# Graph network kernel: one operand of VectorE's compares and of the spline pass' product moved to PSUM

## What was changed

The ramp is copied once into PSUM (PIOTA), and both compares read it there. In the spline passes VectorE copies each group's coefficients from SBUF to PSUM (PCOEF, 60 elements on each partition, one group ahead), and the wide product reads them there; the load of the next coefficients then waits for that copy and no longer for the product. To free PSUM bank 1 some results of TensorE move to other banks. The other operand of each compare and product, and the output, stay in SBUF.

```diff
         WIN, ROW = bank(0, SUM0_W), bank(6, P)
-        HIDP = bank(1, CT * HID)
-        TB = {"n0": 2, "n1": 2, "n2": 2, "n3": 2, "n4": 5, "n5": 2, "n6": 2, "n7": 2}
-        RF = bank(1, NB * 2 * F)
+        PIOTA = bank(1, P)
+        PCOEF = [PS[:, 512 + P + gi * TILES * 4:512 + P + (gi + 1) * TILES * 4] for gi in range(UNIT)]
+        HIDP = bank(2, CT * HID)
+        TB = {"n0": 2, "n1": 4, "n2": 2, "n3": 2, "n4": 5, "n5": 2, "n6": 2, "n7": 2}
+        RF = bank(6, NB * 2 * F)
...
-        YB = bank(3, NB * F)
+        YB = bank(4, NB * F)
...
                         if not (first and gi == 0):
-                            sp.wait_ge(prod_ready, CHUNKS * (gb + g))
+                            sp.wait_ge(coef_copied, gb + g)
...
+            link(v.tensor_copy(PIOTA, IOTA[:, :]))
...
                     if c == 0:
-                        v.tensor_scalar(CARRY[:, :], IOTA[:, :], DELTA[:, bass.ds(g, 1)], None, ALU.is_equal
+                        v.tensor_scalar(CARRY[:, :], PIOTA, DELTA[:, bass.ds(g, 1)], None, ALU.is_equal
                                         ).then_inc(carry_ready, 1)
                     v.tensor_tensor(OH[:, c, :].rearrange("p (j e) -> p j e", e=P),
                                     bc(REL[:, bass.ds(at * CT, CT)], shape),
-                                    IOTA[:, :].unsqueeze(1).to_broadcast(shape), ALU.is_equal).then_inc(oh_ready, 1)
+                                    PIOTA.unsqueeze(1).to_broadcast(shape), ALU.is_equal).then_inc(oh_ready, 1)
+
+                def copy_coefficients(gi, u):
+
+                    dve.wait_ge(coef_in[gi], 16 * (ub + u + 1))
+                    v.tensor_copy(PCOEF[gi], COEF[:, gi, :]).then_inc(coef_copied, 1)
 
                 def body(u, s, first, last):
                     one_hots(u, s)
                     if kind == "spline":
                         gi = s // CHUNKS
+                        if s % CHUNKS == 0 and not (last and gi == UNIT - 1):
+                            copy_coefficients((gi + 1) % UNIT, u if gi < UNIT - 1 else u + 1)
                         dve.wait_ge(gathered[s], 16 * CT * (ub + u + 1))
-                        dve.wait_ge(coef_in[gi], 16 * (ub + u + 1))
+                        dve.wait_ge(coef_copied, gb + u * UNIT + gi + 1)
                         g = slot(s, CELL_W, SUM0_W).rearrange("p j (a f) -> p j a f", f=F)
-                        w = COEF[:, gi, s % CHUNKS * CT * 4:(s % CHUNKS + 1) * CT * 4]
+                        w = PCOEF[gi][:, s % CHUNKS * CT * 4:(s % CHUNKS + 1) * CT * 4]
                         w = w.rearrange("p (j a) -> p j a", a=4).unsqueeze(3).to_broadcast([P, CT, 4, F])
                         v.tensor_tensor(g, g, w, ALU.mult).then_inc(prod_ready, 1)
...
+                elif kind == "spline":
+                    copy_coefficients(0, 0)
+                    edged_units(dve, body, node)
```

More of the change, by code:

```diff
@@ L234, in gnn_program @@
         carry_ready, win_staged, sums_landed = sem("carry_ready"), sem("win_staged"), sem("sums_landed")
-        ea_copied = sem("ea_copied")
+        ea_copied, coef_copied = sem("ea_copied"), sem("coef_copied")
         gathered = [sem(f"gathered{s}") for s in range(SLOTS)]
@@ L735, in node_slot @@
                         products(sem(f"{ph}_rf_ps"), [HT[0:F + 1, :]], [RFW[n][:, :]], 2 * F,
-                                 lambda b: 512 + b * 2 * F)
+                                 lambda b: 6 * 512 + b * 2 * F)
                     if s == 4:
@@ L768, in node_slot @@
                         pe.wait_ge(sem("n4_u_ready"), k + 1)
-                        products(sem("n4_y_ps"), [UT[:, :]], [UW2[:, :]], F, lambda b: 3 * 512 + b * F)
+                        products(sem("n4_y_ps"), [UT[:, :]], [UW2[:, :]], F, lambda b: 4 * 512 + b * F)
                 if n >= 4:
```

## The program it belongs to

```python
# spline, per layer: 4 table rows per edge, weighted by 4 basis coefficients
xw  = jnp.einsum('ni,kio->nko', h, W)
g   = xw[src[:, None], widx]
msg = jnp.einsum('es,eso->eo', basis, g)
agg = jax.ops.segment_sum(msg, dst, num_segments=n)
# degree-normalised sum
out = jax.ops.segment_sum(norm[:, None] * x[from_], to_, num_segments=n)
# edge MLP
messages   = _mlp(jnp.concatenate([nodes[row], nodes[col], edge_features], -1), mW1, mb1, mW2, mb2)
aggregated = jax.ops.segment_sum(messages, col, num_segments=nodes.shape[0])
# message passing, three times
agg = jax.ops.segment_sum(jnp.concatenate([x[dst_f], x[src_f], ea_f], 1) @ W.T + b, dst_f, n)
```

## The kernel as it stood

| what | value |
|---|---|
| time before, median of 3 runs | 16029.34 us (16025.11 to 16039.09) |
| the profiled execution: its own time, its span | 16020.84 us, 16019.0 us |
| GpSimd (POOL) busy | 11662.6 us, 73% |
| TensorE matmuls (PE) busy | 8508.4 us, 53% |
| VectorE (DVE) busy | 4676.1 us, 29% |
| ScalarE (ACT) busy | 1223.3 us, 8% |
| chain of work that ended last | POOL 56%, issue 19%, DMA 11%, PE 11%, DVE 2% |

### One profiled run, no edit

The page is one execution under the profiler, slowest core; times in us unless marked ns, Lnnn a source line. Parts: engine busy times, 40 slices in busy tenths (PEclk is TensorE's granted clock), DMA queues, the critical chain, the costliest instruction groups (busy, mean ns, idle before and its releaser), DMA issues.

```text
span 16019.0 us, 141085 instructions
## 1 busy us (share of the span) xinstructions
PE 8508.4 (53%) x34414; PEld 7187.5 (45%) x34414; DVE 4676.1 (29%) x7932; ACT 1223.3 (8%) x3394; POOL 11662.6 (73%) x11663
## 2 busy tenths in 40 slices
PE   4566666566665444445666654554535555444444
PEld 3344444444444344445565544444434444344444
DVE  6344444344443122222333431111111111111111
ACT  3111111000000000001111110000000000000000
POOL 0677777677776777776777767777767777677777
PEclk9788888777776555556777765555555555555555
DMA  7455555333343111113444431111111111111111
GB/s 308 154 169 178 173 179 171 116 113 113 112 114 88 30 36 36 36 36 96 116 117 117 118 81 28 29 29 29 29 32 29 29 29 29 33 29 31 31 31 30
DMA packets 901719, 1316.92 MB, mean 82 GB/s; under 512 B 434813, under 2 KB 592798, under 8 KB 875950
## 3 DMA queue, kind: packets, MB, share of 16 engines
q0 software_dynamic: 426240, 764.57, 20.2%
q1 hardware_dynamic: 272846, 373.22, 6.8%
q10 hardware_dynamic: 202464, 177.49, 3.9%
HBM read 966.68 MB, written 347.67 MB: 82 GB/s over the span
## 4 chain that ended last, share of the span: by engine, by line
POOL 56%; issue 19%; DMA 11%; PE 11%; DVE 2%; POOLq 1%; ACT 0%; SPq 0%; ACTq 0%; DVEq 0%
POOL BIG L633 56%; PE PS L807 10%; DMA BIG<-t_mp,IDX 7%; DMA BIG<-t_gcn,IDX 3%; PE PS L715 1%; DMA BIG<-t_cell,IDX 0%; POOLq L628 0%; PE PS L701 0%; DMA AG<-acc 0%; PE PS L724 0%; POOLq L367 0%; DVE BIG L1474 0%; DMA t_cell<-BIG 0%; ACT UT L927 0%; DVE ST L1568 0%
## 5 line engine op out<-in xcount | busy, mean ns | idle before, releaser
L807 PE MATMUL PS<-BIG,OH 128*128 128x64 f32 (+3 forms) x23310 | 6154.2, 443 | 3957.7 <-DMA BIG<-t_mp,IDX 2106.4
L807 PEld LDWEIGHTS PS<-BIG,OH 128*128 128x128 f32 x23310 | 5293.2, 304 | 4715.8 <-issue 4288.7
L633 POOL DMA_INDIRECT BIG<-t_mp,IDX x4995 | 4837.8, 969 | 1684.6 <-issue 1549.3
L633 POOL DMA_INDIRECT BIG<-t_cell,IDX x3330 | 3549.4, 1066 | 1541.2 <-issue 1536.3
L1461 DVE TENSOR_TENSOR OH<-REL,IOTA 128x640 f32<-128x640 f32 x2331 | 1916.5, 824 | 3386.8 <-PE PS L807 3324.4
L633 POOL DMA_INDIRECT BIG<-t_p,IDX x1665 | 1663.8, 999 | 544.9 <-issue 544.9
L633 POOL DMA_INDIRECT BIG<-t_gcn,IDX x1665 | 1610.4, 967 | 552.9 <-issue 496.2
L801 PE MATMUL PS<-STG,CARRY 128*128 128x64 f32 (+3 forms) x1554 | 573.4, 469 | 2407.4 <-DMA BIG<-t_mp,IDX 1285.9
L1474 DVE TENSOR_TENSOR BIG<-BIG,COEF 128x1280 f32<-128x1280 f32 x666 | 994.3, 1493 | 2061.1 <-DMA BIG<-t_cell,IDX 2061.1
L801 PEld LDWEIGHTS PS<-STG,CARRY 128*128 128x128 f32 x1554 | 364.1, 291 | 2589.1 <-issue 2485.8
L840 PE MATMUL PS<-BIG 128*128 128x128 f32 x3330 | 657.6, 367 | 803.4 <-DVE BIG L1481 795.0
(11 more groups left out here) (158 smaller groups left out, 3545.6 us busy)
## 6 DMA issues: line engine op xcount, KB each, us to landing
t_cell<-BIG SPq DMA_DIRECT2D x198, 1280.0 KB, 4.5
BIG<-in_dst_row ACTq DMA_DIRECT2D x333, 240.0 KB
BIG<-t_mp,IDX POOLq DMA_INDIRECT x4995
BIG<-t_cell,IDX POOLq DMA_INDIRECT x3330
BIG<-t_gcn,IDX POOLq DMA_INDIRECT x1665
BIG<-in_ef ACTq DMA_DIRECT2D x333, 80.0 KB
BIG<-t_p,IDX POOLq DMA_INDIRECT x1665
BIG<-t_q ACTq DMA_DIRECT2D x333, 48.0 KB
```

Of the source, the lines that this page charges most:

```text
L633: nc.gpsimd.indirect_dma_start(to[:, j, :], None, table, bass.IndirectOffsetOnAxis(ap=IDX[:, at, column:column + 1], axis=0)).then_inc(gat ...
L807: last = nc.tensor.matmul(WIN[:, 0:out_w], OH[:, s % CHUNKS, j * P:(j + 1) * P], src[:, j, :], start=False, stop=(s % CHUNKS == CHUNKS - 1 ...
```

## Expected

GpSimd's pace of 1.244 us per gather was taken as the bound; 345 us less stretch in the spline passes and 140 us elsewhere made 485 us, giving 15,540 us, with a range of 15,400 to 15,700 us.

## Measured

Run time went down by 3.9%.

| | before | after |
|---|---|---|
| median | 16025.65 us (16017.04 to 16039.09, 8 runs) | 15392.87 us (15388.33 to 15400.32, 8 runs) |
| span of the profiled execution | 16019.0 us | 15386.1 us |
| GpSimd busy | 11662.6 us | 11036.5 us |

The ratio is 0.9605 (95% interval 0.9595 to 0.9616): 633 us faster, where 485 us were forecast.

What follows compares the result with a forecast made beforehand.

Steps and rivals of the forecast that it cites:

- what bounds the kernel, and that it stays the bound: All passes: GpSimd's 11,655 gathers set the pace, 1.244 us per gather, and remain the bound as TensorE waits for gathers.
- the mechanism and the total at stake: VectorE operations with two SBUF inputs stretch gathers; some 660 us of GpSimd's 11,662.6 us busy time is stretch.
- the part of the stretch that goes: Spline passes lose 85% of 406 us, 345 us; the other 254 us lose 140 us; 485 us in all.
- that a PSUM input frees the gather: A gather beginning together with an add with one PSUM input took 0.94 us, so the second SBUF input causes the stretch.
- VectorE's price: VectorE gets no slower: 825 ns with a PSUM input, compare 824; 444 coefficient copies fall into its idle time.
- the forecast's strongest other way: Any VectorE operation stretches gathers; 444 copies, some 0.2 us each, add 90 us: 16,120 us; chance of slower 0.04.

## Afterwards

### Why the gain was foreseen and its size was not

**The main cause.** GpSimd issues 11,655 gathers one after the other and sets the pace of all seven passes. In the kernel before, a gather that began while VectorE ran a product or compare with both inputs in SBUF took until that operation's end plus some 0.82 us, instead of 0.944 us. This made gathers 329.4 us longer under products and 295.8 us under compares. With one input in PSUM these sums were 1.0 and 5.2 us, GpSimd's busy time fell from 11,662.6 to 11,036.5 us, and the time by 633 us, from 16025.65 to 15392.87 us. Moving only the compares gained 297 us, moving only the product 310 us; with the copies made and the banks moved but the operands left in SBUF the kernel was 20 us slower than the one before on the same chip.

**Right: what bounds the kernel, and that it stays the bound.** The forecast took GpSimd's pace, 0.944 us for a gather and 0.30 us before it, as the limit before and after. After the change the chain of waits reads:

```profile
POOL 55%; issue 19%; PE 11%; DMA 11%; DVE 2%; POOLq 1%; ACT 0%; SPq 0%; ACTq 0%; DVEq 0%
```

**Right: the mechanism and the total at stake.** The stretch in the kernel before was put at 660 us, and the traces count 659.1.
**Wrong: the part of the stretch that goes.** This is the step that failed. In the spline passes 85% of 406 us was taken off, 345 us; the gathers' busy time there fell from 3549.4 to 3148.7 us, by 401. Of the other 254 us the node stages' own operations, which stay, were to keep nearly half, so that 140 us would go; the busy time of those passes' gathers fell from 8112.0 (4837.8 + 1663.8 + 1610.4) to 7886.6 us, by 225. Together 626 us instead of 485. In the kernel before, all of VectorE's operations besides product, compare and the MLP pass' one-hot made 17.0 us of stretch, where the forecast had left 175 us to what stays. The operations of the node stages (the layers' work between the passes) are about 0.36 us long, and the last 0.13 us of an operation does not delay a gather. So one of them can add some 0.2 us (193 ns was the most in the trace), and only to a gather that begins in its first part. The forecast's share was not worked out from length and lag. Priced so, nearly all of the 660 us lies with the long operations, and the forecast would have been near 15,400 us.

**Right for a weak reason: that a PSUM input frees the gather.** The forecast's evidence was one pair, in which an add from PSUM and a gather began at the same moment and the gather took 0.94 us. That would have been free with SBUF inputs too: in 822 cases of the kernel before a compare with two SBUF inputs began within 0.3 us after a gather that no earlier operation held up, and these gathers were 0 ns longer. So the pair proved nothing, and that the conclusion held was luck. What would have shown it in the same trace are gathers that began inside an operation: 88 in the 688 ns copies from PSUM (448 ns left, 1 ns extra) and 35 in the adds with one PSUM input (351 ns left, no extra).

**Right: VectorE's price.** The compare went from 824 to 815 ns, the product from 1,493 to 1,486. Only the small carry compare grew, from 305 to 348 ns. The forecast counted 444 copies of coefficients; there are 222, of 217 ns each, 48.2 us in all. They lie in idle time of VectorE, which waited only 18.1 us for the coefficients to copy:

```profile
L1471 DVE COPY PS<-COEF 128x60 f32<-128x60 f32 x222 | 48.2, 217 | 18.1 <-DMA COEF<-coef_d 18.1
```

**Did not happen:** the forecast's strongest other way, that any VectorE operation stretches a gather and the copies add 90 us. Products and compares that take as long as before, but read PSUM, hold up nothing.

### What to carry to other kernels

Where GpSimd's issues set the pace, look in the timeline for issues longer than the median that begin inside a VectorE operation, and add up (operation's end − issue's start − a fixed lag, here 0.13 us) per operation: that sum is what a change of operand can give back, and here it came back nearly in full, 625.2 us under products and compares becoming 6.2. Long VectorE operations with two SBUF inputs are the ones to move; if a small or rarely changing operand can lie in PSUM, this costs a short copy. Operations not much longer than the lag can stay as they are. Whether an operation holds issues up is seen only in issues that begin well inside it; one that begins together with it says nothing.

### What the runs showed of the hardware beyond that

**With two SBUF inputs, the order of the starts decides.** Gathers that began more than 30 ns behind a compare from SBUF were 346 ns longer on average (854 gathers); those that began up to 0.3 us before it were 0 ns longer (822 gathers). Close behind is not yet behind: 26 of the 854 began up to 44 ns after the compare with over 150 ns of it left, and were not held. What a compare costs differs from pass to pass with it: in the message passing passes, where 54% of the compares began within 0.3 us after a gather, one cost 0.12 us of stretch on average (122.9 us in all); in the MLP pass, where 19% did, it cost 0.21 us (71.3 us).

**The extra is the rest of the operation less about 130 ns:** 624 ns left and 495 ns extra for the products. Put from the other end, held gathers ended 0.82 us after the operation (median 818 ns for products, 817 for compares).

**One SBUF input can be enough, and need not be.** In the changed kernel the MLP pass' one-hot, with one tensor input in SBUF, 640 elements in 0.54 us, still holds gathers up: 100 of them by 155 ns. A reduction over 768 elements in 1.47 us, also with one SBUF input, does not: 63 gathers with 690 ns left were 1 ns longer. The timeline of the changed kernel shows first the one and then the other:

```profile
8063.55 0.54 DVE L1499 TENSOR_SCALAR BIG<-BIG,QSLOT 96x640 f32<-96x640 int32 x1
8063.69 1.21 POOL L635 DMA_INDIRECT BIG<-t_p,IDX  x1 [0.30 <-issue]
```

```profile
2955.41 1.47 DVE L1311 TENSOR_REDUCE XC<-AG 128x192 f32<-128x768 f32 x1
...
2956.21 0.94 POOL L635 DMA_INDIRECT BIG<-t_cell,IDX  x1 [0.30 <-issue]
```

The Trainium skill, "SBUF — State Buffer", section "Who interferes with whom", says that `tensor_scalar` can enter the 2-port modes, in which it can contend with GpSimd, and that `tensor_reduce` on this chip never contends. The two pairs of rows agree with it. With each wide compare replaced by five such one-input compares on SBUF, gathers that began in one were 45 ns longer on average.

**Such a one-input operation also counts when it begins after the gather, and can be held up itself.** In the changed kernel the MLP pass' one-hot follows the compare. 61 gathers of that pass that began under a compare from PSUM were 78 ns longer on average, 4.7 us in all. The one-hot began 0.30 to 0.47 us after each of them, and each ended 118 to 122 ns after the one-hot's end. The 818 gathers of the other passes that began under a compare from PSUM were 0.3 ns longer. In 73 cases the one-hot began later, 0.48 to 0.72 us after a gather: the gather then took its usual time, and the one-hot took 693 ns on average instead of its median of 545. The changed kernel's timeline has both:

```profile
7505.64 0.81 DVE L1464 TENSOR_TENSOR OH<-REL,PS 128x640 f32<-128x640 f32 x1
...
7505.89 1.14 POOL L635 DMA_INDIRECT BIG<-t_p,IDX  x1 [0.30 <-issue]
...
7506.36 0.54 DVE L1499 TENSOR_SCALAR BIG<-BIG,QSLOT 96x640 f32<-96x640 int32 x1
```

```profile
6938.82 0.95 POOL L635 DMA_INDIRECT BIG<-t_p,IDX  x1 [0.30 <-issue]
...
6939.34 0.74 DVE L1499 TENSOR_SCALAR BIG<-BIG,QSLOT 96x640 f32<-96x640 int32 x1
```
